# Neighbour terms from the turned normed rows, halves for the last graph, and a new instruction order in a graph kernel

**Profile.** How to read it: one execution, slowest core, us unless ns; L and a number is a source line. 1 busy time by engine, 2 the same in 40 slices (tenths; PEclk the granted TensorE clock), 3 DMA queues, 4 the chain that set the end, 5 groups by cost and what they waited for, 6 DMA issues and landing times.

```text
span 464.9 us, 8212 instructions
## 1 busy us (share of the span) xinstructions
PE 451.0 (97%) x2616; PEld 383.0 (82%) x2616; DVE 424.6 (91%) x1101; ACT 351.7 (76%) x636; POOL 147.7 (32%) x165
## 2 busy tenths in 40 slices
PE   8999999999999999999999999999999999998886
PEld 7778778888888888888888888888888888887675
DVE  4979978999999999999999999999999998988986
ACT  3485667878879787877978787896878789595693
POOL 3134163233424224332422423241342324131110
PEclk9999999999999999999999999999999999999999
DMA  8220210200203020020303011030301100000001
GB/s 335 90 90 2 62 52 1 113 10 20 111 24 113 25 113 25 22 93 24 113 25 115 23 35 80 24 115 23 114 23 60 55 25 1 23 2 23 2 23 47
DMA packets 7242, 26.42 MB, mean 57 GB/s; under 512 B 800, under 2 KB 800, under 8 KB 5152
## 3 DMA queue, kind: packets, MB, share of 16 engines
q1 hardware_dynamic: 7200, 25.90, 15.0%
HBM read 21.70 MB, written 4.19 MB: 56 GB/s over the span
## 4 chain that ended last, share of the span: by engine, by line
PE 79%; DVE 6%; issue 5%; ACT 5%; POOL 2%; DMA 1%; POOLq 0%; DVEq 0%; ACTq 0%
PE X L1212 16%; PE G L1338 8%; PE G L1323 5%; PE Z L1196 4%; PE R L1196 4%; PE Z L1198 4%; PE Z L1197 4%; PE R L1198 4%; PE R L1197 4%; PE X L1262 3%; PE G L1298 2%; PE HN L1198 2%; PE HN L1196 2%; PE HN L1197 2%; PE IN L1196 2%
## 5 line engine op out<-in xcount | busy, mean ns | idle before, releaser
L1212 PE MATMUL X<-A_ring,nat_hi 128*128 128x512 f32 x192 | 78.2, 407 | 0.0
L1212 PE MATMUL X<-A_ring,nat_lo 128*128 128x512 f32 x192 | 75.4, 393 | 0.0
L1338 PEld LDWEIGHTS G<-hp,probT 128*128 128x128 f32 x480 | 60.0, 191 | 4.9 <-ACT probT L455 1.8
L1338 PE MATMUL G<-hp,probT 128*128 128x128 f32 x480 | 61.3, 275 | 1.3 <-ACT probT L455 1.3
L405 ACT ACTIVATE tr<-R,bias 128x512 f32<-128x512 f32 x48 | 33.4, 695 | 26.1 <-PE R L1198 25.9
L269 POOL TENSOR_TENSOR hT_lo<-hT,hT_hi 128x512 fp32r<-128x512 f32 x19 | 25.4, 1339 | 79.1 <-ACT hT_hi L373 58.8
L448 ACT ACTIVATE e<-g,nb 128x512 f32<-128x512 f32 x64 | 46.5, 726 | 4.2 <-DVE nb L855 3.0
L455 ACT COPY probT<-G 128x512 f32<-128x512 f32 x60 | 35.5, 592 | 16.8 <-PE G L1323 15.2
L862 DVE SCALAR_TENSOR_TENSOR prob<-e 128x512 f32<-128x512 f32 x64 | 44.6, 699 | 4.0 <-ACT e L449 3.7
L449 ACT ACTIVATE e<-g,nb 128x512 f32<-128x512 f32 x64 | 45.9, 717 | 0.0
L1212 PEld LDWEIGHTS X<-A_ring,nat_hi 128*128 128x128 f32 x192 | 36.0, 188 | 8.5 <-DVE nat_lo L748 0.9
(11 more groups left out here) (144 smaller groups left out, 1220.5 us busy)
## 6 DMA issues: line engine op xcount, KB each, us to landing
adj_raw<-in_adj SPq DMA_DIRECT2D x16, 1024.0 KB, 4.9
x_ring<-in_x SPq DMA_DIRECT2D x16, 256.0 KB, 2.7
out_x<-out_sb SPq DMA_DIRECT2D x8, 256.0 KB, 2.0
out_x<-inner_in SPq DMA_DIRECT2D x8, 256.0 KB, 2.0
inner_in<-in_inner SPq DMA_DIRECT2D x1, 384.0 KB, 5.7
outer_in<-in_outer SPq DMA_DIRECT2D x1, 325.0 KB, 5.2
```

The costliest lines, as they stand in the source:

```text
L1212: mm = pe.matmul(X[:], part[s][:, c], A_ring[:, (k - s) % RING, c], start=(c == 0 and part is nat_hi), stop=(c == C - 1 and part is nat_lo))
L1338: mm = pe.matmul(own[:, c * D:(c + 1) * D], probT[:, c, j], hp[:, (k + 3) % RING, j, 0:D], start=(j == 0), stop=(j == C - 1))
```

**Old kernel.**

| | us |
|---|---|
| median of three runs | 466.82 (466.74 to 468.75) |
| profiled execution, whole | 466.79 |
| its span, first to last instruction | 464.9 |
| PE busy | 451.0 (97%) |
| DVE busy | 424.6 (91%) |
| ACT busy | 351.7 (76%) |
| POOL busy | 147.7 (32%) |

**Computes.**

```python
A = (adj != 0)
h = relu(layernorm(x))
for i in range(3):
    m = h @ weight[i]
    aggr = einsum('bst,bsd->btd', A, m)
    gi, gh = aggr @ w_ih.T + b_ih, h @ w_hh.T + b_hh     # each r, z, n
    r, z = sigmoid(i_r + h_r), sigmoid(i_z + h_z)
    n = tanh(i_n + r * h_n)
    h = (1 - z) * n + z * h
x = x + h
h = relu(layernorm(x)) @ W.T
e = leaky(h @ a1 [:, None] + h @ a2 [None, :])            # slope 0.2
att = softmax(where(adj > 0, e, -9e15))
x = x + att @ h
```

**Patch.** Five things are done. The neighbour terms of the last two graphs (iterations 18 and 19) come from one product of h2T with the second attention vector, read 128 columns wide, in place of four transposes of hp; they wait for h2T and no longer for hp. For the last graph the normed rows are announced after two blocks and after four, and turned, passed through relu and projected in halves, the second half through bank R. The store of the last graph is one DMA for each block. And all engines get a new order in head, `full(i)` and tail, with the same instructions.

```diff
+    def h2T_parts(i, hi=C):
+        return i - GA + (1 if not gru_done(i) else 1 if hi < C else 2)
...
             def store(j):
-                sp.wait_ge(out_done, (j + 1) * C)
-                sp.dma_start(out[j], out_sb[j % 2][:]).then_inc(stored[j % 2], 16)
+                if j < B - 1:
+                    sp.wait_ge(out_done, (j + 1) * C)
+                    sp.dma_start(out[j], out_sb[j % 2][:]).then_inc(stored[j % 2], 16)
+                else:
+                    for c in range(C):
+                        sp.wait_ge(out_done, j * C + c + 1)
+                        sp.dma_start(out[j][:, c], out_sb[j % 2][:, c]).then_inc(stored[j % 2], 16)
...
-            def attention_input(i, k):
+            def attention_input(i, k, lo=0, hi=C):
                 if on(i, GA):
-                    act.wait_ge(h2_turned, i - (GA - 1))
-                    act.activation(h2T[:], (Z if gru_done(i) else G0)[:], ACT.Relu).then_inc(h2T_done, 1)
+                    act.wait_ge(h2_turned, h2T_parts(i, hi))
+                    act.activation(h2T[:, lo * P:hi * P], ((Z if lo == 0 else R) if gru_done(i) else G0)[:, lo * P:hi * P], ACT.Relu).then_inc(h2T_done, 1)
...
                     for c in range(C):
                         nd = dve.tensor_scalar(h2n[:, c], x2[:, i % 3, c], mv2[:, c, 0:1], rstd2[:, c:c + 1], ALU.subtract, ALU.mult)
-                    nd.then_inc(h2n_done, 1)
+                        if c == C - 1 or (gru_done(i) and c == C // 2 - 1):
+                            nd.then_inc(h2n_done, 1)
...
-            def turn_normed(i, k):
+            def turn_normed(i, k, lo=0, hi=C):
                 if on(i, GA):
-                    pe.wait_ge(h2n_done, i - (GA - 1))
-                    own = Z if gru_done(i) else G0
-                    for c in range(C):
+                    pe.wait_ge(h2n_done, h2T_parts(i, hi))
+                    own = (Z if lo == 0 else R) if gru_done(i) else G0
+                    for c in range(lo, hi):
...
-            def project(i, k):
+            def project(i, k, lo=0, hi=C):
...
-                    pe.wait_ge(h2T_done, i - (GA - 1))
+                    pe.wait_ge(h2T_done, h2T_parts(i, hi))
...
-                    mm.then_inc(hp_mm, 1)
+                    if hi == C:
+                        mm.then_inc(hp_mm, 1)
...
             def neighbour_terms(i, k):
-                if on(i, GB):
+                if last_step(i - 1) or gru_done(i - 1):
+                    pe.wait_ge(h2T_done, h2T_parts(i - 1))
+                    pe.matmul((HN if gru_done(i - 1) else G0)[:], wT[:, D + 1:D + 2].broadcast_to([P, P]), h2T[:],
+                              start=True, stop=True).then_inc(fj_mm, 1)
+                elif on(i, GB):
...
-            mask(0, 0)
             natural_high0(0, 0)
-            whh_high()
...
+            mask(0, 0)
+            neighbours_low(0, 0, 0)
```

More of the change, by code:

```diff
@@ L320, in _ @@
             natural_low0(4, 0)
-            for i in range(5, 16):
+            scale2(4, 0)
+            centre2(4, 0)
+            normed2(4, 0)
+            norm_scale(5, 1)
+            state_low(4, 0, 1)
+            for i in range(6, 16):
                 full(i)
+            natural_low0(15, 3)
+            scale2(15, 3)
             centre2(15, 3)
-            scale2(15, 3)
             normed2(15, 3)
@@ L501, in _ @@
             candidate(0, 0, 0)
+            normed(1, 1)
             natural_high(1, 1, 1)
-            wi_high(2)
-            normed(1, 1)
             natural_high0(1, 1)
@@ L585, in _ @@
             candidate(4, 0, 1)
+            reset_gate(4, 0, 0)
             turned_prob(4, 0, 3)
-            reset_gate(4, 0, 0)
+            attention_input(4, 0, 0, 4)
             state_high(4, 0, 2)
-            attention_input(4, 0)
-            for i in range(5, 16):
-                full(i)
+            natural_high(4, 0, 2)
+            update_gate(4, 0, 0)
+            normed(5, 1)
+            candidate(4, 0, 0)
+            values(4, 0)
+            for i in range(5, 15):
+                full(i)
@@ new lines, in _ @@
+            neighbours_high(15, 3, 2)
+            state_high(14, 2, 1)
+            update_gate(15, 3, 2)
+            natural_high(15, 3, 1)
+            reset_gate(15, 3, 2)
+            own_candidate(15, 3, 2)
+            exps(15, 3, 0)
+            exps(15, 3, 1)
+            neighbours_high(15, 3, 1)
+            exps(15, 3, 2)
+            turned_prob(15, 3, 0)
+            first_state_high(15, 3)
+            first_state(15, 3)
+            turned_prob(15, 3, 1)
+            candidate(15, 3, 2)
@@ L595, in _ @@
+            reset_gate(15, 3, 1)
+            own_candidate(15, 3, 1)
+            neighbours_high(15, 3, 0)
+            exps(15, 3, 3)
+            turned_prob(15, 3, 2)
+            own_candidate(15, 3, 0)
+            update_gate(15, 3, 1)
+            candidate(15, 3, 1)
+            reset_gate(15, 3, 0)
+            turned_prob(15, 3, 3)
+            attention_input(15, 3, 0, 4)
+            state_high(15, 3, 2)
             natural_high(15, 3, 2)
             update_gate(15, 3, 0)
+            candidate(15, 3, 0)
@@ L1495, in _ @@
-            turn_state(4, 0, 2)
-            for i in range(5, 16):
-                full(i)
+            for i in range(4, 15):
+                full(i)
+            neighbour_terms(15, 3)
+            from_state(15, 3, 2, HN)
+            from_state(15, 3, 2, Z)
+            from_neighbours(15, 3, 2, Z)
+            turn_state(15, 3, 1)
+            from_neighbours(15, 3, 2, R)
+            from_neighbours(15, 3, 2, IN)
+            turn_result(15, 3)
+            from_state(15, 3, 1, R)
+            neighbours(15, 3, 1)
```

512 lines of the change are left out of this document (253 added, 259 removed).

**Estimate beforehand.** The loop was taken as bound by TensorE, the drain by the chain through all engines. Head -0.8, loop -0.3, drain -1.55 and store -0.1 sum to -2.75, so 466.8 - 2.8 = 464.0 us, range 462.0 to 467.0.

**Effect.** Faster: a run takes 0.62% less time than it did.

The changed kernel took 464.31 us in the median of 13 runs (462.85 to 464.94), against 466.74 for the kernel before (464.89 to 468.75). The ratio is 0.9938, interval 0.992 to 0.9955. That is 0.6% faster, with 464.0 forecast and 462.0 to 467.0 as the range. The runs of after lie in two groups, five from 462.85 to 463.37 at a mean granted clock of 0.997 to 0.998, and eight from 464.11 to 464.94 at 0.994 to 0.996; experiments 5, 9 and 12 look into that. The profiled execution is of the first group: 462.99 us, span 461.1. One run of the kernel before beside experiments 5 to 8 took 757.98, in a slow state at a clock of 0.559, and is left out everywhere.

A forecast was written before the change was run, and what follows sets the result against it.

The forecast's parts named there:

- head: Pipeline fill: moving VectorE's mask of graph 0 starts the first transposes and everything behind them 0.8 earlier; -0.8, bounds -0.1 to -1.8.
- loop: Eleven full iterations: the new order shortens the wait for two late new states; -0.3, bounds -0.7 and +3.3.
- drain: Graphs 12 to 14 and the last graph: -1.9 for earlier scores plus 0.35 delay, -1.55, from -2.3 to -0.5.
- store: End of the kernel: four stores instead of one for the last graph; -0.1, between -0.6 and +0.4.
- the early scores are paid back: Drain, VectorE: graph 14's scores ahead of the new state; last graph's normed rows start near 444.65, not 444.30, +0.35.
- The product: Last graph's neighbour rows: one product from h2T priced at 1.03, low end 0.65, high end twice 1.03.
- The step on POOL: Head: POOL's last small step for the first layer norm should end near 7.7 and not 8.51.
- The two late new states: Loop: VectorE starts the new state 0.46 after its sources in two of eleven iterations; new order gains up to 0.7.
- The tight place: Loop, second softmax row's transposes: PE's work of 7.8 against the other engines' 7.7, so no slack.
- rival 4: Loop misses the second softmax row's transposes in every iteration, 0.4 each, 4.4 in all: 468.7; chance 0.14.
- the bad end: Store of the last graph: no bytes saved and slower issue of the four stores, +0.4.
- Rival 2: Early graph 2: POOL's split of normed rows blocks VectorE's reset product, taking back the head's advance: 464.8; chance 0.22.

The follow-up runs named there:

- exp. 5: Kernel after, with one store of 256 KB for the last graph instead of four of 64 KB: 463.82 us, ratio 0.9927 to the kernel before.
- 9: Kernel after with one store and fourteen filler products in TensorE's wait for the last normed rows: 463.65 us, ratio 0.9914 to the kernel before.
- 12: Kernel after with one store and seven filler products in TensorE's wait for the last normed rows: 462.65 us, ratio 0.9907 to the kernel before.
- 8: Kernel after with one store, last normed rows ahead of graph 13's second softmax row on VectorE: 463.64 us, ratio 0.9932 to the kernel before.
- exp. 1: Kernel before with only the new order up to the end of iteration 4: 465.72 us, ratio 0.998.
- exp. 2: Kernel before with only the new order of iterations 5 to 15: 466.31 us, ratio 0.9993.
- exp. 3: Kernel before with only the new order from iteration 16 on, the product and the halves, one store: 465.55 us, ratio 0.9989.
- Experiment 6: Kernel before, old order, with the neighbour-row product for the last graph alone, ahead of its projection; no halves, one store: 467.08 us, ratio 1.0005.
- experiment 11: Kernel before with only VectorE's mask of graph 0 moved to just ahead of the split of the first neighbour rows: 466.55 us, ratio 0.998.
- Experiment 4: Kernel before, orders unchanged, with twenty one-column memsets of an unused tile ahead of VectorE's first statistics: 466.03 us, ratio 0.9984.
- experiment 7: Kernel after with the last graph's normed rows, h2T and projection whole instead of in halves: 464.06 us, ratio 0.9938 to the kernel before.
- 10: Kernel after, one store, ten fillers, last normed rows ahead of graph 13's second softmax row, ScalarE's values ahead of turned_prob 1: 463.91 us, ratio 0.9924.

**Why the prediction was right, and where it was not.**

The time came out within 0.4 of the forecast and the change is faster, as forecast. That is partly luck. By the two traces the change gains 3.83, by the medians 2.43, with 2.75 forecast: two terms were too small, one had the wrong sign, and a fall of the clock in most runs, which no case held, took back what the forecast lacked.

| term | forecast | by the two traces | run by itself, median |
|---|---|---|---|
| head | -0.8 | -1.25 | -1.15 (exp. 1) |
| loop | -0.3 | -1.40 | -0.56, with a first iteration 1.17 longer than the others (exp. 2) |
| drain | -1.55 | -1.58 | -1.32 (exp. 3) |
| store | -0.1 | +0.40 | -0.36 in the profile when taken out (exp. 5) |
| clock | none | 0 in the profiled run | a last output 1.46 later in exp. 5 |

- **Drain.** Right in size, and for the reasons given as far as the runs show them. Against the start of its drain, the last normed rows start 0.25 later (forecast 0.35: the early scores are paid back), the scores follow 1.73 sooner (forecast 1.9), and 0.1 is won behind them. The product was sized well: 1.03 forecast, 0.96 and 0.86 from its start to the next instruction. "Late next is the softmax of the last graph on ScalarE" agrees with the trace of after, where ScalarE starts it as soon as the offsets are there. Experiment 6 shows that the product gains nothing in the old order, where it delays the whole projection and ScalarE's copy of it; in the changed kernel it delays the second half alone. So the order, with its +0.35, belongs to the gain; how much of the gain is the order's alone is not shown.
- **Head.** The step on POOL came true to within 0.1 (7.81 for 7.7, transposes at 9.54). What failed is "I take -0.8" as kept, and the rest of the head at nothing. The mask by itself keeps some 0.3 at iteration 4, since its 1.22 fall into VectorE's chain to the first new state; the rest of the 1.1 comes from the rest of the order. The first product on the new state is 0.70 earlier in experiment 1 than in before, with the statistics out of its way, and 0.26 in experiment 11; and a wait of 0.27 for agg_lo at 67.65 in the trace of before is still there in experiment 11 and gone in experiment 1. Together these are 0.97 of the 1.09.
- **Loop.** The mis-sized term: -1.4 lies outside its bounds of -0.7 and +3.3. The two late new states were read as a place with no slack, and the mask between kept part and new state as the cure. Experiment 4 removes them without touching the order: they go with VectorE's step from one block of instructions to the next, and 0.83 of the 1.40 is theirs. The other 0.57 (295.59 to 295.02) was costed at nothing: PE is busy in all of both loops, with the same work, and the new order takes 26.8 an iteration where the old one, in experiment 4, takes 26.81 to 26.92. The two groups of transposes fewer, costed at nothing, are worth some 0.01 of the 0.05: from the last transpose of a group to the second product behind it it is 0.346 on average in experiment 4, and two such steps inside groups take 0.341. What else the 0.05 is made of, the runs don't settle. The tight place, the second softmax row's transposes, held in every iteration; rival 4 did not come.
- **Store.** The sign was wrong; the bad end ("with slower issue +0.4") came. The last issue came 1.96 behind the output's start, with 1.27 forecast: the four issues start 0.5 apart on average, where I had 0.33, and a quarter of the bytes saves 0.1 at most.
- **Rival 2**, the port, did not come either. VectorE's reset product began first and was not held; POOL's split took 1.68, where the fourteen others take 1.28 to 1.30:

```profile
43.55 0.68 DVE L811 SCALAR_TENSOR_TENSOR rv<-tr,hnb 128x512 f32<-128x512 f32 x1
```

```profile
43.70 1.68 POOL L269 TENSOR_TENSOR nat_lo<-h,nat_hi 128x512 fp32r<-128x512 f32 x1 [0.96 <-DVE nat_hi L776]
```

  This is the rule of the Trainium skill that the prediction named (SBUF — State Buffer, Who interferes with whom): the one that is issued first goes on and the other waits. With the earlier trace rows the case has both directions.
- **Range.** The good end of the drain, -2.3, leaves out its own +0.35; and with it and -1.8 for the head the sum is 462.3, not the 462.0 that the range has.
- **What no case held.** The earlier scores leave PE idle for 1.73 at 440.8, longer than any wait of the earlier trace rows. In the profiles of experiments 5 (1.73) and 8 (1.25) the clock fell behind that wait, in those of after (1.73) and experiment 7 (2.24) it did not. The spans differ by 3.8, the medians by 2.4; that agrees with such a fall in most runs of after, of which eight of thirteen take some 1.3 more at the lower mean clock. Over all runs, a mean clock of 0.996 or less stands in 22 of 41 with the new drain and no filler (after, experiments 3, 5, 7, 8), and in none of the 18 with fillers (9, 10, 12). So the wait matters, and filling it helps. But it is not needed for such a run: before has them too, 11 of the 79 beside the experiments, each 1.5 to 2.0 above the median, and so has one of the 60 runs with the old drain (1, 2, 4, 6, 11). No profile caught one of those.

**What to carry to other kernels.**

A wait of TensorE in a drain has two prices, its length and a clock that may fall behind it; look at the granted clock in several runs, and count the filler in the instructions that it really issues. A shorter path to one step pays only if it delays nothing that is late next: in experiment 6 the product stood ahead of the projection and gave back there what it had won. And before a lone late instruction in a loop is explained by the order, look for a packet of instructions beside it, and move it by adding a few idle instructions far ahead.

**What was not expected of the hardware.**

- An instruction of VectorE behind what the packets show as a step to the next block of instructions came 0.3 to 0.4 late, at three places seen here. By adding twenty instructions (iteration 4's projection started at 104.34, 104.19 in before) the kernel before gained 0.84 (466.87 to 466.03).
- TensorE's clock fell to 1.2 GHz for at least 3.2 us behind a wait of only 1.73, in one more profile behind one of 1.25, and not in two others behind waits of 1.73 and 2.24. Why in some only is open.
- Four stores of 64 KB landed 1.7 to 1.9 each after their issue, one of 256 KB after 2.0, so the issues and not the bytes set the end.
